# Running 14 expert tiles between the stages of the last chunk: one plan for the expert stage becomes two

## The edit

There are now two plans. The first is made while the last chunk's feed-forward runs, from the row counts of the first three chunks: it counts full tiles only and takes 14 of them, tiles 0 to 13. These tiles begin right behind the feed-forward, in straight-line code (`early_step`). On every engine the stages of the last chunk (turn, style, routing, rank, gates, expert biases) are placed between those steps. The second plan covers the rows that are left and is made beside tiles 8 and 10; the remaining 25 tiles run in the old loop. The number of tiles stays at 39.

For this the weights are loaded earlier: experts 0 and 1 behind the last chunk's attention, expert 2 beside the last chunk's feed-forward, experts 5 to 7 once its second residual has been added. The last chunk's x3, x4, xn3 and rotation buffers move into the room of weights no longer needed, and its results into other PSUM banks. In the early steps the up product has only banks 0 and 1 for both tile parities (before: a pair for each), and ScalarE instead of VectorE makes the high half. GpSimd sends the last chunk's rows between the adds of tiles 5 to 7. What follows is the core of the diff.

```diff
+EARLY_TURNS = 2
+EARLY = 2 + EARLY_TURNS * STEPS
...
 TURN1_BANK = (0, 0, 4, 4)
+TURN3_BANK = (4, 4, 4, 6)
+ROUTE_BANK = (0, 0, 0, 3)
...
         w2 = sb("w2", [P, KF, D])
+        w2_words = w2[:].rearrange("p f d -> p (f d)")
+        late_x3 = w_ada[:].rearrange("p k (n d) -> p (k n) d", d=D)
+        late_xn3 = w2_words[:, 0:TT * D].rearrange("p (n d) -> p n d", d=D)
+        late_x4 = w2_words[:, TT * D:2 * TT * D].rearrange("p (n d) -> p n d", d=D)
+        late_rot = [w[:, CT * i:CT * i + CT].rearrange("p (n x e) -> p n x e", n=TT, e=2)
+                    for w in (w2_words, h3_rot) for i in range(2)]
+        x3_of = [x3, x3, x3, late_x3]
+        xn3_of = [xn3, xn3, xn3, late_xn3]
+        x4_of = [x4, x4, x4, late_x4]
+        rot_of = [rot, rot, rot, late_rot]
...
+            def load_weights(e):
+
+                sp.wait_ge(w_out.sem, w_out.of(e // 2, 32 * (e % 2 + 1)))
+                if e > 0:
+                    sp.wait_ge(weights_in, e * 16)
+                sp.dma_start(w_moe[:, e * WE:(e + 1) * WE], w_dram[e]).then_inc(weights_in, 16)
...
+                if c + 2 == NCH:
+                    sp.wait_ge(ctx_ready[1].sem, ctx_ready[1].of(NCH, 0))
+                    for e in range(2):
+                        load_weights(e)
                 store_part(c + 1, 2)
                 load_part(c + 1, 3)
+            load_weights(2)
             store_part(NCH - 1, 3)
-
-            def load_weights(first, last):
...
-
-            sp.wait_ge(w_out.sem, w_out.of(NCH, 0))
-            sp.wait_ge(ctx_ready[1].sem, ctx_ready[1].of(NCH, 0))
-            sp.dma_start(w_moe[:, 0:WE], w_dram[0]).then_inc(weights_in, 16)
-            load_weights(1, FIRST_HALF)
-
             sp.dma_start(xs_dram[E * CAP:E * CAP + P, :], empty[:]).then_inc(rest_out, 16)
+            for e in range(3, FIRST_HALF):
+                load_weights(e)
+
+            sp.wait_ge(x2b_ready.sem, x2b_ready.of(NCH - 1, 1))
+            sp.wait_ge(x3_ready.sem, x3_ready.of(NCH - 1, 2))
+            for e in range(FIRST_HALF, E):
...
                 rest_i[0:1, :], engines=[mybir.EngineType.SP], min_val=0, max_val=E * CAP - P)
             for rest in rests:
                 sp.dma_start(xs_dram[bass.ds(rest, P), :], empty[:]).then_inc(rest_out, 16)
-
-            sp.wait_ge(x_stored.sem, x_stored.of(NCH, 0))
...
 
             pool.sem_inc(added, 2)
-            with pool.Fori(0, TILES // STEPS) as i:
+            pool.wait_ge(x_stored.sem, x_stored.of(NCH - 1, 0))
+            for n in range(6):
+                add_rows(n, n % 2, n % STEPS)
+            dispatch(NCH - 1, range(0, 2))
+            add_rows(6, 0, 0)
+            dispatch(NCH - 1, range(2, TT))
+            add_rows(7, 1, 1)
+            confirm(NCH)
+            for n in range(8, EARLY):
+                add_rows(n, n % 2, n % STEPS)
+            pool.wait_ge(x_stored.sem, x_stored.of(NCH, 0))
+            with pool.Fori(0, TURNS - EARLY_TURNS) as i:
                 for m in range(STEPS):
-                    add_rows(i * STEPS + m, m % 2, m)
-            for n in range(TILES // STEPS * STEPS, TILES):
+                    add_rows(i * STEPS + EARLY + m, (EARLY + m) % 2, (EARLY + m) % STEPS)
+            for n in range(LEFT, TILES):
...
+
+            def high(n, j, m, g):
+
+                act.wait_ge(h32_ready, n * 2 + g + 1)
+                act.activation(h_hi[m][:, 4 * g:4 * g + 4, :], h32[j][:, 4 * g:4 * g + 4, :], ACT.Copy
+                               ).then_inc(hi_ready, 1)
...
 
                 act.wait_ge(xs_f_ready, n + 1)
                 act.wait_ge(gates_ready, n + 1)
-                load_rows(r, j, e)
-
+                act.wait_ge(weights_in, e * 16 + 16)
+                load_rows(r, j)
+
+            feed_forward_in(NCH - 1)
+            feed_forward(NCH - 1, range(5))
+            act.wait_ge(plan_ready, 1)
+            act.wait_ge(rows_sent.sem, rows_sent.of(NCH - 1, 0))
             row_at = values_of(tile_ri, 0, 4, E * CAP)
+            for n in range(2):
+                load_rows(row_at[n], n)
+            split_high(NCH - 1, 3)
+            feed_forward(NCH - 1, range(5, KF))
             expert = values_of(tile_ei, 0, 4, E - 1)
-            act.wait_ge(rest_out, 16 * (E + 1))
-            act.wait_ge(rows_sent.sem, rows_sent.of(NCH, 0))
+            act.wait_ge(w_out.sem, w_out.of(NCH, 0))
             for n in range(2):
-                load_rows(row_at[n], n, expert[n])
+                act.wait_ge(weights_in, expert[n] * 16 + 16)
+                act.sem_inc(weights_seen, 1)
             for n in range(2):
                 rows_after(n, n, row_at[n + 2], expert[n + 2])
-                hidden(n, n, expert[n], 0)
-                hidden(n, n, expert[n], 1)
-            with act.Fori(0, TURNS) as i:
+                for g in range(2):
+                    hidden(n, n, 0, expert[n], g)
+                    high(n, n, n, g)
+
+            def early_step(n, row, e_after, e):
+
+                j = n % 2
+                if n + 2 == EARLY:
+                    act.wait_ge(rest_out, 16 * (E + 1))
+                    act.wait_ge(rows_sent.sem, rows_sent.of(NCH, 0))
+                rows_after(n, j, row, e_after)
+                hidden(n, j, 0, e, 0)
+                high(n, j, n % 3, 0)
+                if n == 6:
+                    token_gates(NCH - 1)
+                scaled(n - 2, j)
+                hidden(n, j, 0, e, 1)
+                high(n, j, n % 3, 1)
+
+            for first in range(2, EARLY - 2, 4):
...
+                        norm3(NCH - 1)
+                    if n == 5:
+                        rows(NCH - 1)
+                    if n == 9:
+                        store(NCH - 1)
+            act.wait_ge(plan_ready, 2)
...
+            def plan_early():
+
+                tiles_of(0, EARLY, region[:], 1.0 - P)
+                plan_step(dve.tensor_scalar(row_step[:], n_tiles[:], -float(P), float(CAP), ALU.mult, ALU.add))
+                rows_of_tiles(0, EARLY)
+                plan_step(dve.tensor_copy(tile_ri[:, 0:EARLY], tile_r[0:1, 0:EARLY]))
+                plan_step(dve.tensor_copy(tile_ei[:, 0:EARLY], tile_e[0:1, 0:EARLY]))
+                turns_of(0, EARLY_TURNS, EARLY_TURNS)
...
+            def plan_late_tiles():
+                tiles_of(EARLY, ENTRIES, base[:, 0:E], 0.0)
...
+            def plan_late_rows():
+                rows_of_tiles(EARLY, ENTRIES)
...
+            planned[0] += 1
+            dve.wait_ge(plan, planned[0])
+            plan_early()
+            base_after_early()
+            split_low(NCH - 1, 3)
+            (_, _, second_residual, rotate, norm3, style_stats, style_scale, style_apply, choose,
+             token_gates, find_place, copy_gates, accumulate, fill_rows) = stages
+            second_residual(0)
+            for n in range(2):
+                early_rows_in(n)
+            second_residual(1)
+            rotate()
+            dve.wait_ge(w_out.sem, w_out.of(NCH, 0))
+            low(0, 0, 0, 0)
+            early_rows_in(2)
+            low(0, 0, 0, 1)
+            norm3()
             for g in range(2):
-                halves(0, 0, 0, g)
-            rows_in(2, 0, 2)
-            for g in range(2):
-                halves(1, 1, 1, g)
-            with dve.Fori(0, TURNS) as i:
+                low(1, 1, 1, g)
+
+            def early_step(n, *pieces):
+
+                early_rows_in(n + 1)
+                low(n, n % 2, n % 3, 0)
+                outputs(n - 2, n % 2)
+                for piece in pieces:
+                    piece()
+                low(n, n % 2, n % 3, 1)
+
+            def rest_of_rows():
+                dve.tensor_copy(rest_i[:], next_row[0:1, :]).then_inc(rest_ready, 1)
+
+            early_step(2, style_stats)
+            early_step(3, style_scale)
+            early_step(4, style_apply)
+            early_step(5, choose)
+            early_step(6, find_place, token_gates)
+            early_step(7, fill_rows, rest_of_rows)
+            early_step(8, plan_late_tiles, copy_gates)
+            early_step(9, accumulate)
+            early_step(10, plan_late_rows)
+            for n in range(11, EARLY):
+                early_step(n)
+            with dve.Fori(EARLY_TURNS, TURNS) as i:
                 for j in range(STEPS):
-                    rows_in(i * STEPS + j + 3, (j + 1) % 2, (j + 3) % STEPS)
+                    late_rows_in(i * STEPS + j + 3, (j + 1) % 2, (j + 3) % STEPS)
                     halves(i * STEPS + j + 2, j % 2, (j + 2) % 3, 0)
                     outputs(i * STEPS + j, j % 2)
...
-            def step(n, j, m, turn, e, e_before):
+            def early_step(n, e, e_before):
 
 
                 tile_in(n)
                 for f in range(KF):
-                    up(j, e, f)
+                    if n > 0 and f % 4 == 0:
+                        pe.wait_ge(h32_ready, (n - 1) * 2 + f // 4 + 1)
+                    up(n % 2, 0, e, f)
+                    if n > 1:
+                        if f % 4 == 0:
```

(173 more changed lines are left out.)

157 lines of the change are left out of this document (78 added, 79 removed).

## The program it belongs to

```python
x = adapter(x, domain_id)              # down, gelu, a matrix per domain, up, layer norm
x = attention_block(x, mask, bias, t)  # adaptive norm, 16 heads, feed-forward of 1024
x = rotate(x, theta, phi)              # features in groups of 4
# mixture of experts
h = layer_norm(x) * ln_g + ln_b
h = instance_norm_over_tokens(h) * gamma[:, None, :] + beta[:, None, :]
h_flat = h.reshape(-1, D)
probs = softmax(h_flat @ router_w)
gates, idx = top_k(probs, 2);  gates = gates / gates.sum(-1, keepdims=True)
combine = zeros((N, E)).at[arange(N)[:, None], idx].add(gates)
hid = relu(einsum('nd,edf->nef', h_flat, exp_w1) + exp_b1)   # D=256, E=8, FF=1024
eout = einsum('nef,efd->ned', hid, exp_w2) + exp_b2
return x + einsum('ned,ne->nd', eout, combine).reshape(x.shape)
```

## The kernel as it stood

| | us |
|---|---|
| median of 3 runs | 748.38 |
| the profiled execution's own time | 741.56 |
| its span in the trace | 739.8 |
| TensorE busy (share of the span) | 562.4 (76%) |
| VectorE busy (share of the span) | 485.6 (66%) |
| ScalarE busy (share of the span) | 262.2 (35%) |
| GpSimd busy (share of the span) | 260.1 (35%) |

### Its profile

The page is one execution under the profiler, slowest core; times in us unless marked ns, Lnnn a source line. Parts: engine busy times, 40 slices in busy tenths (PEclk is TensorE's granted clock), DMA queues, the critical chain, the costliest instruction groups (busy, mean ns, idle before and its releaser), DMA issues.

```text
span 739.8 us, 15939 instructions
## 1 busy us (share of the span) xinstructions
PE 562.4 (76%) x5032; PEld 420.8 (57%) x5033; DVE 485.6 (66%) x1318; ACT 262.2 (35%) x548; POOL 260.1 (35%) x161
## 2 busy tenths in 40 slices
PE   2619497997779786789574953167999999999992
PEld 1516283585754656638472452155877777777771
DVE  5673786799889799736987136833656565655651
ACT  1215443435343153243332301022444454443441
POOL 0731726349046561166804120400323222323222
PEclk9559689999898898899796995569999999999997
DMA  8623473120316333084132476566223222222220
GB/s 287 226 82 94 149 257 124 54 92 23 114 66 250 114 113 116 16 299 171 58 115 90 167 246 247 194 215 211 49 43 48 36 45 38 43 45 38 47 43 1
DMA packets 41165, 86.31 MB, mean 117 GB/s; under 512 B 7321, under 2 KB 31810, under 8 KB 37026
## 3 DMA queue, kind: packets, MB, share of 16 engines
q1 hardware_dynamic: 22896, 65.13, 25.2%
q0 software_dynamic: 7200, 8.60, 6.9%
q10 hardware_dynamic: 11026, 12.02, 5.5%
HBM read 57.20 MB, written 29.44 MB: 117 GB/s over the span
## 4 chain that ended last, share of the span: by engine, by line
PE 54%; DVE 27%; DMA 7%; issue 5%; POOL 3%; ACT 3%; ACTq 1%; SPq 0%; DVEq 0%; POOLq 0%
PE bank L1756 9%; PE bank L1576 6%; PE bank L1745 5%; PE bank L1747 4%; PE bank L1746 4%; PE bank L1757 4%; PE bank L1585 4%; PE bank L1473 2%; DMA w_moe<-w_split 2%; PE bank L1540 2%; DMA stage<-in_moe_w 2%; PE bank L1556 2%; PE bank L1530 2%; DVE stats L956 2%; PE bank L1491 2%
## 5 line engine op out<-in xcount | busy, mean ns | idle before, releaser
L1745 PE MATMUL bank<-xs_f,w_moe 128*128 128x128 f16 x624 | 124.6, 222 | 7.3 <-issue 5.6
L631 POOL DMA_INDIRECT out_x<-x_kept,ids x39 | 62.5, 1602 | 189.8 <-DVE x_kept L1393 156.1
L1747 PE MATMUL bank<-xs_f,w_moe 128*128 128x128 f16 x624 | 124.6, 222 | 0.0
L1746 PE MATMUL bank<-xs_f,w_moe 128*128 128x128 f16 x624 | 124.3, 222 | 0.0
L833 ACT ACTIVATE stage<-bank,cols 128x128 f32<-128x128 f32 x312 | 88.5, 378 | 89.0 <-PE bank L1747 57.3
L1745 PEld LDWEIGHTS bank<-xs_f,w_moe 128*128 x624 | 61.8, 99 | 43.2 <-issue 14.3
L1756 PE MATMUL bank<-w_moe,split 128*128 x208 | 79.2, 383 | 0.6
L579 POOL DMA_INDIRECT dispatched<-disp,slot x32 | 35.9, 1122 | 120.3 <-DVE disp L1175 55.9
L1576 PE MATMUL bank<-w_moe 128*128 128x512 f32 x128 | 62.4, 650 | 3.1 <-ACT w_moe L709 3.1
L923 DVE SCALAR_TENSOR_TENSOR split<-stage,split 128x2048 f16<-128x2048 f32 x16 | 42.0, 2627 | 32.9 <-ACT split L659 32.9
L1746 PEld LDWEIGHTS bank<-xs_f,w_moe 128*128 x624 | 62.0, 99 | 2.8
(11 more groups left out here) (247 smaller groups left out, 1202.9 us busy)
## 6 DMA issues: line engine op xcount, KB each, us to landing
stage<-in_moe_w SPq DMA_DIRECT2D x16, 1024.0 KB, 8.3
w_split<-split SPq DMA_DIRECT2D x16, 1024.0 KB, 4.9
w_moe<-w_split SPq DMA_DIRECT2D x8, 2048.0 KB, 8.3
w_moe<-in_bias SPq DMA_DIRECT2D x8, 1024.0 KB, 10.9
xs<-dispatched ACTq DMA_DIRECT2D x41, 130.0 KB, 2.1
w_moe<-in_x_f SPq DMA_DIRECT2D x4, 512.0 KB, 5.8
w_moe<-in_x_t SPq DMA_DIRECT2D x4, 512.0 KB, 4.7
out_x<-x4b ACTq DMA_DIRECT2D x4, 512.0 KB, 3.2
```

What stands on the lines that cost most here:

```text
L631: pool.indirect_dma_start(out=out[:, :], out_offset=bass.IndirectOffsetOnAxis(ap=ids[m][:, 0:1], axis=0), in_=ys[j], in_offset=None, bound ...
L1745: pe.matmul(o, hi, xs_f[j][:, k, :], start=(k == 0), stop=False)
L1746: pe.matmul(o, hi, xs_f[j][:, KD + k, :], start=False, stop=False)
L1747: mm = pe.matmul(o, lo, xs_f[j][:, k, :], start=False, stop=(k == KD - 1))
```

## Forecast, written ahead of the run

VectorE's short steps bound the hole, TensorE the expert stage. Feed-forward end 436.3, early stage 90 and remainder 158 gave a 684 us span floor; with 15 us of stalls, about 40 us saved, it predicted 707 us, range 693 to 722.

## Measured

The kernel now needs 3.7% less time.

The kernel takes 719.53 us (median of 4 runs, 716.42 to 724.25) against 748.38 us (4 runs, 743.61 to 749.55): a ratio of 0.9632, 95% interval 0.9564 to 0.9699, 28.9 us less. The profiled execution is the slowest of the four (724.25 us, span 722.5 us), while that of before (741.56 us) took less than any of its four timed runs, so the two traces lie only 17.3 us apart.

A forecast was written before the change was run, and what follows sets the result against it.

The forecast's parts named there:

- The hole and what bounds it: Between 430 and 487 us TensorE is busy only 16.2 us; VectorE's chain of short steps, 33.6 us busy, sets the pace.
- the clock would stay up: With the hole filled, TensorE's clock stays up, besides about 40 us saved; no size of its own given.
- The feed-forward as a fixed start: The last chunk's feed-forward ends at 436.3 us, and the sum for the changed kernel starts from there.
- A floor of 90 us and 15 us of stalls for the early stage: Behind the feed-forward: 14 tiles 77 us, the last chunk's products about 10, the start about 3; stalls estimated at 15 us.
- three reasons named for stalls: Early stage: one bank pair for the up product, chunk pieces delaying row copies, row loads meeting weight loads; together 15 us.
- one pair of banks for the up product: In the early tiles the up product has only one pair of banks; part of the 15 us of stalls.
- VectorE's pieces: In the early stage each piece of the chunk delays the next tile's copy of rows; part of the 15 us.
- Row loads meeting weight loads: In the early stage row loads meet 2 MB weight loads of 8.3 us; part of the 15 us of stalls.
- 158 us from tile 14 to the end: The remaining 25 tiles and the drain should take 228 - 12 x 5.85 = 158 us.
- The tile rate: In the expert stage, bound by TensorE, a tile takes 5.85 us: 26.5 tiles in 155 us.
- The count: From 511.8 us the kernel before ran 37 tiles and the drain in 228 us.
- The danger of a slower kernel: Early steps lock each other: 14 tiles take over 145 us (10 us each), time about 755 us; slower 0.03.

The follow-up runs named there:

- another kernel with the wait in its old place: The changed kernel without the interleaving: on every engine all last-chunk stages first, then tiles 0 to 13 in a row; 748.12 us, ratio 1.0052 to the kernel before.

## Afterwards

### Why the forecast held, and which terms of its sum were off

**The main cause.** The kernel is 28.9 us faster (719.53 us against 748.38; 23.8 us on another chip) because 14 expert tiles run while VectorE works through the last chunk's short steps. The interleaving itself carries it. With the two plans, the early weights and the early rows, but with the chunk's stages first and the tiles behind them, the kernel took 748.12 us against 745.03 for the kernel before (ratio 1.0052), 9.5 us of it in a wait that no run explains; with the earlier weights alone 743.92 against 744.08 (ratio 0.9996). From the feed-forward's end to the row transposes of tile 14 the changed kernel needs 97.4 us, the kernel before 134.6, the one with the tiles behind the stages 127.5.

**The hole and what bounds it: right.** The forecast said that TensorE stood almost idle between the feed-forward and the expert stage, held up by VectorE, and that the tiles would fit in. Between 455 and 487 us TensorE went from 7.92 us busy at half clock to 28.73 us at full clock, VectorE from 19.10 to 26.77 us. That the clock would stay up was right there; it fell elsewhere, to 0.79 and 0.81 behind single waits. The Trainium skill ("TensorE: Matmul & The Clock Gate", Part 1: The HAM clock gate) says that the array's clock is halved by default and that activity releases it. The trace agrees, with 0.50 granted in the idle stretch before and 1.00 in the filled one.

**The feed-forward as a fixed start: wrong.** The forecast took its end, 436.3 us, over unchanged. From its first product it took 39.3 us instead of 31.7. ScalarE waited in the middle of its activations for the last sent row (landed at 427.2 us) and then read registers and issued loads, so TensorE stood 4.0 us and ran the next products more slowly. With that wait moved behind the activations the stage took 35.8 us, which another kernel with the wait in its old place reached too (35.9), and the time shows no gain (721.63 us against 720.26 for the changed kernel): the loads were then issued beside 2 MB weight loads, and TensorE waited 3.1 us for the rows. In the profiled pair the stage also began 10.8 us later; a second profile of the same program began 5.6 us later, so half of it is spread. In all six profiles of changed or edited kernels VectorE waits 5.8 to 7.3 us at the second chunk's output, which in the profile of before it doesn't; whether the change brings this about stays open.

**A floor of 90 us and 15 us of stalls for the early stage: near in the sum, and partly for other reasons.** 14 tiles and the chunk's products were put at 90 us at the least. Measured are about 100 us (97.4 to tile 14's transposes, which lie in the middle of tile 13's step, and 3 more), 10 above that floor. The waits in the trace alone come to some 14 us (9.6, 4.3 and 0.5), so the floor was put too high: where nothing held them up, early steps took 5.5 to 5.6 us and not 5.85. Of the three reasons named for stalls, one pair of banks for the up product was the main one: when ScalarE turned to something else, the up product stopped, 9.6 us in all. Most of what it turned to had not been seen: reading ten register values ahead of tiles 2 and 6 and six ahead of tile 10, about 4 us each time. With the reads put where ScalarE waits anyway, the kernel took 711.95 us, 8.3 us less than the changed kernel beside it (720.26), and the up product's wait fell from 10.2 to 1.1 us. VectorE's pieces cost TensorE one wait of 4.3 us, for the copy of the gates, which stood behind pieces of the late plan. Row loads meeting weight loads, the third, cost 0.2 us as the change stands.

**158 us from tile 14 to the end: mis-sized.** Measured are 167 us (170.4 from the middle of tile 13's step, less 3). The tile rate was right: from tile 14's transposes to the last ones 5.98 us a tile now and 5.91 before (149.4 and 147.8 us for 25). The count was wrong. The forecast had TensorE stand behind the weight loads until 511.8 us in the kernel before, with 37 tiles to come. But from 486.3 to 511.8 us TensorE was busy for 19.8 us, on tiles 0 to 3, and waited only 3.8 us at the end, for rows. The row transposes at 511.8 us were those of tile 4, in the middle of tile 3's step, so 35.5 tiles followed them; 228 - 10.5 x 5.91 = 166 us. That is 8 us too few.

**The sum.** Forecast: 436.3 + 90 + 15 + 158 = 699 us of span, told as 707 us of time, 41 us under the median of before. Measured: 454.7 + 100.4 + 167.4 = 722.5 us. The feed-forward's end misses by 18.4 us (7.6 in the stage, 10.8 ahead of it), the last term by 9.4, and the early stage gives 4.6 back. The measured 719.53 us lies inside the range, near its upper end: 28.9 us saved where 41 were forecast. That it lies inside is partly luck: the profiled span is 23.5 us above the forecast one, and the medians lie further apart than the two profiled executions (28.9 us against 17.3).

**The danger of a slower kernel** was put on early steps that lock each other to 10 us a tile. They locked less: of the twelve intervals between row transposes from tile 2 to tile 14, ten took 8.1 us or less, two 10.8 and 12.9. By the forecast's own terms 145 us in place of 105 would have come to about 747 us, the time of before, and not 755. It is the kernel with the stages first and the tiles behind them that came out slower.

### What to carry to other kernels

A hole in the busiest engine that another engine's chain of short steps causes is filled by independent work between those steps, not by getting the next stage's inputs ready sooner: here early weights alone gave nothing that can be measured (743.92 us against 744.08), and the same tiles behind the stages made the kernel 0.5% slower. Before interleaving, list every instruction that the engine which evicts the filler's results has to carry out between evictions (waits for landed data, register reads, load issues). With one pair of accumulator banks such pieces stopped the matmuls here, and moving three batches of reads was worth another 8.3 us. When a rate is taken from a trace, count the tiles at the mark from the trace and not from the loop.

### What the runs showed of the hardware

Reading values into ScalarE's registers is dear. In the changed kernel one load of a table took 0.3 to 2.1 us and each value 0.15 us more (name, then duration in ns: least, median, most):

```profile
L845 ACTq FUSED_REGOPS  x104: 51/147/178, 427.7 to 699.9; - x104
...
L845 ACTq TENSOR_LOAD <-tile_ri x10: 297/508/1344, 427.2 to 698.2; - x10
L845 ACTq TENSOR_LOAD <-tile_ei x10: 312/1140/2111, 437.1 to 698.7; - x10
```

The Trainium skill ("DMA: Bandwidth & Descriptors", Latency and other measured facts) gives about 600 ns as the floor of a `tensor_load`. Here the shortest took 297 ns and the longest 2111 ns, and the measurement decides.

Short stops of TensorE cost more than their length. Behind the 4.3 us wait at the expert biases (511.7 to 516.0 us) the products took 0.31 us where they had taken 0.22, and started 0.11 us apart where it had been 0.06; the granted clock was 1.00 from 505 to 511.6 us and 0.64 from 516 to 523. Behind the 4.0 us wait in the feed-forward it was 0.79 (433.3 to 455 us), against 1.00 in the second half of the feed-forward before.

Waits of up to 9.5 us for which no engine or queue of the trace answers stand in all six profiles of changed or edited kernels, and none in that of the kernel before. Every one of them ends within a run of GpSimd's indirect sends or less than 2 us behind its last one: 5.8 to 7.3 us on VectorE at the second chunk's output, 3.3 to 3.6 us on ScalarE in the early stage of the four interleaved kernels, 9.5 us where the stages came first and the tiles behind them. What releases them was not found.
